# Two W2 chunks ahead of W1 in the load queue, and a router on four column quarters

### What does this kernel compute?

```python
x = x + gnn(layernorm(x), edge_index, edge_type, ...)     # ends with  out @ wo.T + bo
xf = layernorm(x)
logits = xf @ Wr + br                                     # (96, 8): the router
topv, _ = lax.top_k(logits, 2)
masked = jnp.where(logits >= topv[:, 1:2], logits, -jnp.inf)
weights = jax.nn.softmax(masked, axis=-1)
h = gelu(einsum('td,edh->eth', xf, W1) + b1[:, None, :])  # W1: (8, 1024, 128)
expert_out = einsum('eth,ehd->etd', h, W2) + b2[:, None, :]   # W2: (8, 128, 1024)
x = x + einsum('etd,te->td', expert_out, weights)
```

### What does the change do?

The load order puts W2's first two chunks ahead of W1 (positions 28 and 29) and its third between W1's second and third. Both early W2 chunks are split by ScalarE and VectorE before the residual; the split of W2's third chunk now stands on VectorE behind `hidden(1)`, the one of the fourth at the end, and the split of the bias b2 moves behind `hidden(0)`. The router's weights become the stationary operand, padded with zeros to 32 columns, and the tokens move. Eight matmuls go to four quarters of the output partitions; ScalarE copies the result, and one more matmul inside W1's second chunk adds up the four quarters (`fold`) and turns the result to tokens by experts. GpSimd prepares the padded weights and `fold`. TensorE's order of work is otherwise the same. `done_count` replaces `last_chunk_of(...) + 1` in the waits (left out below), because chunks are no longer multiplied in the order in which they are loaded.

```diff
+QUARTER = P // 4
...
-ORDER += [(m, i) for m in (WIV, WO, W1, W2) for i in range(CPM)]
+ORDER += [(m, i) for m in (WIV, WO) for i in range(CPM)]
+ORDER += [(W2, 0), (W2, 1), (W1, 0), (W1, 1), (W2, 2), (W1, 2), (W1, 3), (W2, 3)]
+
+MULTIPLIED = [c for c in range(CHUNKS) if ORDER[c][0] != W2] + [c for c in range(CHUNKS) if ORDER[c][0] == W2]
...
+        wr_wide = sb("wr_wide", [P, KT, QUARTER])
+        fold = sb("fold", [P, EXPERTS])
...
+        logitT = scratch[:, P:P + N]
...
+        def done_count(m, h):
+
+            return MULTIPLIED.index(last_chunk_of(m, h)) + 1
...
+            pool.memset(wr_wide[:, :, :], 0.0).then_inc(pool_step, 1)
+            pool.tensor_tensor(fold[:, :], ident[:, 0:EXPERTS], ident[:, QUARTER:QUARTER + EXPERTS], ALU.add)\
+                .then_inc(pool_step, 1)
+            for j in (2, 3):
+                pool.wait_ge(pool_step, 6 + j)
+                last = pool.tensor_tensor(fold[:, :], fold[:, :], ident[:, QUARTER * j:QUARTER * j + EXPERTS], ALU.add)
+                last.then_inc(pool_step if j == 2 else fold_ready, 1)
...
+            pool.wait_ge(cols_landed, 16)
+            pool.wait_ge(pool_step, 9)
+            pool.tensor_copy(wr_wide[:, :, 0:EXPERTS], wr[:, :, :]).then_inc(wr_ready, 1)
...
             act.copy(b2_stack, b2_sb).then_inc(b2_hi, 1)
+            split_hi(28)
+            split_hi(29)
             split_hi(32)
-            split_hi(33)
             act.wait_ge(x1_centered, 4)
             act.activation(x1_sq[:, :, :], x1c[:, :, :], ACT.Square).then_inc(x1_squared, 1)
-            split_hi(34)
+            act.wait_ge(router_done, 1)
+            act.copy(logitT[:, :], aux[0][:, 0:N]).then_inc(logitT_out, 1)
...
-            dve.wait_ge(low_rows_ready, 1)
-            dve.wait_ge(b2_hi, 1)
-            dve.scalar_tensor_tensor(b2_stack, b2_stack.bitcast(F32), low_rows[STACK_ROWS, :], b2_sb,
-                                     ALU.mult, ALU.add).then_inc(b2_split, 1)
-            split_lo(32)
+            split_lo(28)
+            split_lo(29)
...
-            split_lo(33)
...
-                then(dve.scalar_tensor_tensor(logit[:, :], aux[0][0:N, 0:EXPERTS], rstd_n[:, 1:2], br_sb[:, :],
+                then(dve.scalar_tensor_tensor(logit[:, :], aux[0][0:N, 128:128 + EXPERTS], rstd_n[:, 1:2], br_sb[:, :],
...
             hidden(0)
-            split_lo(34)
+            dve.wait_ge(low_rows_ready, 1)
+            dve.wait_ge(b2_hi, 1)
+            dve.scalar_tensor_tensor(b2_stack, b2_stack.bitcast(F32), low_rows[STACK_ROWS, :], b2_sb,
+                                     ALU.mult, ALU.add).then_inc(b2_split, 1)
             weigh(0)
             hidden_lo(0)
             hidden(1)
-            split_lo(35)
+            split_lo(32)
             weigh(1)
             hidden_lo(1)
+            split_lo(35)
...
-            quad_chunk(28, quad_places(w1_bank[0]), x1c, ready_x1)
+            quad_chunk(30, quad_places(w1_bank[0]), x1c, ready_x1)
             pe.wait_ge(x1_sums, 1)
             nc.tensor.matmul(stat[0:N, 128:129], part[:, 0], mean_w[:, 0:1], start=True, stop=True)\
                 .then_inc(x1_var_done, 1)
+            pe.wait_ge(wr_ready, 1)
             for kt in range(KT):
-                last = nc.tensor.matmul(aux[0][0:N, 0:EXPERTS], x1c[:, kt], wr[:, kt], start=(kt == 0), stop=(kt == KT - 1))
-            last.then_inc(logits_done, 1)
-            quad_chunk(29, quad_places(w1_bank[0]), x1c, ready_x1)
+                j = QUARTER * (kt % 4)
+                last = nc.tensor.matmul(aux[0][j:j + QUARTER, 0:N], wr_wide[:, kt], x1c[:, kt], start=(kt < 4),
+                                        stop=(kt >= 4))
+            last.then_inc(router_done, 1)
+
+            def sum_logits(t, last):
+                if t == 1:
+                    pe.wait_ge(fold_ready, 1)
+                    pe.wait_ge(logitT_out, 1)
+                    nc.tensor.matmul(aux[0][0:N, 128:128 + EXPERTS], logitT[:, :], fold[:, :], start=True, stop=True)\
+                        .then_inc(logits_done, 1)
+
+            quad_chunk(31, quad_places(w1_bank[0]), x1c, ready_x1, after_tile=sum_logits)
             pe.wait_ge(x1_rdiag, 1)
             strips(stat, 256, ones, rdiag[:, 1], True, True).then_inc(x1_rstd_done, 1)
-            quad_chunk(30, quad_places(w1_bank[1]), x1c)
+            quad_chunk(33, quad_places(w1_bank[1]), x1c)
...
-            quad_chunk(31, quad_places(w1_bank[1]), x1c)
+            quad_chunk(34, quad_places(w1_bank[1]), x1c)
...
-                split_chunk(32 + 2 * half, h_hi, h_lo, w2_bank)
+                split_chunk((28, 32)[half], h_hi, h_lo, w2_bank)
                 for quarter in W2_QUARTERS:
-                    split_chunk(33 + 2 * half, h_hi, h_lo, *quarter)
+                    split_chunk((29, 35)[half], h_hi, h_lo, *quarter)
```

More of the change, by code:

```diff
@@ L246, in gnn_ffn_kernel @@
         x1_rstd_done = sem("x1_rstd_done")
+        wr_ready = sem("wr_ready")
+        fold_ready = sem("fold_ready")
+        router_done = sem("router_done")
+        logitT_out = sem("logitT_out")
         logits_done = sem("logits_done")
@@ L406, in value_rows @@
             def value_rows(h):
-                act.wait_ge(chunk_done, last_chunk_of(WV, h) + 1)
+                act.wait_ge(chunk_done, done_count(WV, h))
                 act.activation(cut(nat, h), stat[0:N, :], ACT.Copy, scale=rstd_n[:, 0:1]).then_inc(v_nat, 1)
@@ L425, in v2n_copy @@
             def v2n_copy(h):
-                act.wait_ge(chunk_done, last_chunk_of(WIV, h) + 1)
+                act.wait_ge(chunk_done, done_count(WIV, h))
                 act.copy(v2n[:, 8 * h:8 * h + 8], iv_bank[h][0:N, :].rearrange("p (h d) -> p h d", h=8))\
@@ L528, in evacuate @@
                 else:
-                    dve.wait_ge(chunk_done, last_chunk_of(m, i) + 1)
+                    dve.wait_ge(chunk_done, done_count(m, i))
                     to, count = quad(k, i), KG
@@ L689, in _ @@
             dve.wait_ge(xb_ready, 1)
-            residual(chunk_done, last_chunk_of(WO, 0) + 1, 0, 4, tiles(acc[0], 4))
+            residual(chunk_done, done_count(WO, 0), 0, 4, tiles(acc[0], 4))
             residual(tile_done, 1, 4, 6, tiles(acc[1], 2))
             residual(tile_done, 2, 6, 7, tiles(aux[0], 1))
-            residual(chunk_done, last_chunk_of(WO, 1) + 1, 7, 8, tiles(aux[2], 1))
+            residual(chunk_done, done_count(WO, 1), 7, 8, tiles(aux[2], 1))
             dve.wait_ge(x1_ready, 4)
@@ L738, in hidden @@
             def hidden(h):
-                dve.wait_ge(chunk_done, last_chunk_of(W1, h) + 1)
+                dve.wait_ge(chunk_done, done_count(W1, h))
                 dve.tensor_tensor(quad(hid, h), tiles(w1_bank[h], KG), of_token(rstd[:, 1], KG), ALU.mult)\
```

### What did one profiled run look like?

One profiled execution on the slowest core, in us unless ns is written; L12 is line 12 of the kernel. 1 busy time (PEld: TensorE's weight loads), 2 busy tenths in 40 slices (PEclk: granted clock), 3 DMA queues, 4 the chain that ended last, 5 costly groups with the idle time before them and its releaser, 6 DMA issues.

```text
span 134.2 us, 4262 instructions
## 1 busy us (share of the span) xinstructions
PE 123.7 (92%) x1920; PEld 105.2 (78%) x1920; DVE 73.5 (55%) x156; ACT 48.3 (36%) x87; POOL 17.0 (13%) x46
## 2 busy tenths in 40 slices
PE   6999989999999999999999999994199989999992
PEld 2499966997898599789967768994198979877881
DVE  0645949966037823448789970400903949767031
ACT  3040055060733023049992845105600704492000
POOL 7206089940000000000000000000000010000000
PEclk9999999999999999999999999999757999999999
DMA  4999999999999999999999999999500000000012
GB/s 151 398 420 414 422 422 418 418 381 396 413 423 415 422 418 427 420 420 415 418 413 427 420 324 358 420 418 418 237 27 0 0 5 5 0 0 5 0 32 85
DMA packets 6421, 39.00 MB, mean 291 GB/s; under 512 B 1210, under 2 KB 1674, under 8 KB 1796
## 3 DMA queue, kind: packets, MB, share of 16 engines
q1 hardware_dynamic: 6100, 38.49, 70.8%
q10 hardware_dynamic: 304, 0.25, 0.6%
HBM read 38.34 MB, written 0.39 MB: 289 GB/s over the span
## 4 chain that ended last, share of the span: by engine, by line
PE 46%; DMA 36%; DVE 10%; ACT 3%; issue 2%; SPq 0%; DVEq 0%
DMA ring<-weights 36%; PE acc L779 24%; DVE w_lo L602 7%; ACT w_hi L398 3%; PE stat L779 2%; PE aux L840 2%; PE aux L842 2%; PE aux L841 2%; PE aux L779 2%; PE stat L840 2%; PE stat L842 1%; PE stat L841 1%; PE aux L1022 1%; DVE part L701 1%; PE aux L1009 1%
## 5 line engine op out<-in xcount | busy, mean ns | idle before, releaser
L779 PE MATMUL acc<-k,ring 128*64 128x96 f32 x704 | 30.8, 247 | 0.0
L779 PEld LDWEIGHTS acc<-k,ring 128*64 128x64 f32 x704 | 29.5, 137 | 1.2 <-issue 0.7
L602 DVE TENSOR_TENSOR w_lo<-ring,w_hi 128x2048 fp32r<-128x2048 f32 x10 | 22.8, 2285 | 7.6 <-ACT w_hi L398 7.6
L398 ACT CAST w_hi<-ring 128x2048 fp32r<-128x2048 f32 x10 | 18.8, 1898 | 18.4 <-DMA ring<-weights 18.4
L779 PE MATMUL acc<-q,ring 128*64 128x96 f32 x512 | 22.4, 247 | 0.0
L779 PEld LDWEIGHTS acc<-q,ring 128*64 128x64 f32 x512 | 21.3, 137 | 1.0 <-issue 0.8
L779 PEld LDWEIGHTS acc<-xc,ring 128*64 128x64 f32 x256 | 10.7, 137 | 1.6 <-DMA ring<-weights 1.6
L779 PE MATMUL acc<-xc,ring 128*64 128x96 f32 x256 | 11.4, 247 | 0.5 <-DMA ring<-weights 0.3
L378 POOL TENSOR_SCALAR hot<-scratch,ecol_f,code 128x96 bf16<-128x96 f32 x12 | 11.1, 942 | 3.8 <-DVE code L546 3.8
L383 POOL TENSOR_TENSOR rstd_n<-rscr_n,mhalf 96x1 f32<-96x1 f32 x1 | 0.6, 570 | 80.3 <-DVE rscr_n L704 80.3
L403 ACT CAST w_hi<-ring 128x512 fp32r<-128x512 f32 x8 | 4.4, 616 | 16.0 <-DMA ring<-weights 16.0
(11 more groups left out here) (177 smaller groups left out, 173.5 us busy)
## 6 DMA issues: line engine op xcount, KB each, us to landing
ring<-weights SPq DMA_DIRECT2D x36, 1024.0 KB, 18.9
x_sb<-xT SPq DMA_DIRECT2D x1, 240.0 KB, 2.9
out<-v2n_all SPq DMA_DIRECT2D x1, 192.0 KB, 2.1
out<-v2n_all SPq DMA_DIRECT2D x2, 96.0 KB, 1.7
x_sb<-xT ACTq DMA_DIRECT2D x1, 144.0 KB, 3.1
b_all<-b ACTq DMA_DIRECT2D x3, 32.0 KB
cols_sb<-cols SPq DMA_DIRECT2D x1, 56.0 KB, 7.4
ecol<-edge_cols SPq DMA_DIRECT2D x1, 18.0 KB, 8.6
```

The source lines that it names most:

```text
L398: act.copy(w_hi[:, parts_of(c)], ring[:, c % RING]).then_inc(hi_done, 1)
L602: dve.tensor_tensor(w_lo[:, parts_of(c)], ring[:, c % RING], w_hi[:, parts_of(c)].bitcast(F32), ALU.subtract).then_inc(lo_done, 1)
L779: last = nc.tensor.matmul(to[j:j + STRIP, first:first + N], w[:, j:j + STRIP], rhs, start=start, stop=stop)
```

### How fast was the old version?

| | |
|---|---|
| time, median of 3 runs | 134.71 us (134.41 to 136.02) |
| the profiled execution's own time | 135.94 us |
| its span in the profile | 134.2 us |
| TensorE (PE) busy | 123.7 us, 92% |
| VectorE (DVE) busy | 73.5 us, 55% |
| ScalarE (ACT) busy | 48.3 us, 36% |
| GpSimd (POOL) busy | 17.0 us, 13% |
| DMA | 39.00 MB, mean 291 GB/s |
| chain that ended last | PE 46%, DMA 36%, DVE 10%, ACT 3% |
| granted TensorE clock, mean | 0.975 |

### What happened to the run time?

The edit saved 5.8% of the run time.

The changed kernel took 127.31 us (median of four runs, 126.99 to 128.28). The kernel before took 135.37 us in the runs it is compared with (134.41 to 136.33). The ratio is 0.9416, 95% interval 0.9321 to 0.9512: faster by 8.06 us between the medians. Ratios leave out every run that took over 1.5% more than the fastest of the same kernel. The profiled execution took 126.99 us with a span of 125.1 us; that of before took 135.94 us with 134.2 us.

What follows compares the result with a forecast made beforehand. TensorE was taken to be held by the order of VectorE's list; 4.7 + 2.6 + 0.6 + 0.45 is 8.4 us, all on TensorE's path, taking 134.7 to 126.3 us, with a range of 125.0 to 128.6.

Steps and rivals of the forecast that it cites:

- The gap: TensorE's idle time before the residual, behind the first W2 chunk's split: the whole 4.7 us should go.
- The early splits: High and low splits of the two early W2 chunks, ahead of the residual: end near 90.9, ahead of TensorE.
- The half clock: TensorE's work behind the idle time, 3.00 us at 0.50 and 4.50 at 0.74: takes about 1.5 and 3.3, saving 2.6.
- The wait for the sum of squares: TensorE's 0.64 us wait goes, as the second split no longer stands ahead of that sum.
- The router: Router's 1.50 us on TensorE, put at half on quarters, less about 0.3 for the adding matmul: 0.45 us net.
- The gates and the late splits: Gate chain starts about 1.7 us later, should end inside W1's third chunk; later W2 splits end before TensorE asks.

### Why was the prediction right?

The forecast was 126.3 us (125.0 to 128.6), faster; the measured time is 127.31 us, 8.06 us below the kernel before.

**The main cause.** The gain comes from what stands ahead of the residual additions in VectorE's list, and from when it is loaded. Before, the low split of a W2 chunk stood there and waited for a load that landed at 92.2 us; TensorE, ready at the same time, idled 4.70 us and then ran at half clock. The change loads two W2 chunks earlier, so that what stands ahead of the residual is ready in time. Shown by putting one split of a late chunk back ahead of the residual, with load order and router left changed: 134.5 us, with a gap of 4.72 us and the granted clock at 0.50 behind it. With the new order of loads and splits but the old router it took 127.93 us.

**The gap, forecast 4.7 us.** The stretch that holds it shrank by 4.87 us. The early splits ended at 90.2, forecast 90.9 (this execution was 0.56 us ahead before the change acts), and the residual then waited 0.29 us for TensorE.

**The half clock, forecast 2.6 us.** The forecast's own rows give 2.67 (7.50 us less 1.50 and 3.33). The stretch from the mean of x1 to W1 shrank by 2.49 us, from 7.60 to 5.11, with the granted clock at 1.00 instead of 0.50 and 0.74. That this is the idle gap's doing was assumed in the forecast. It was shown by filling the gap with added matmuls and taking the short wait at the variance away: the residual came as late as before, the clock stayed at 1.00, and the kernel took 132.89 us against 135.35. The Trainium skill, page "TensorE: Matmul & The Clock Gate", section "What's actually happening", says that the gate has two states, 1.2 GHz by default and 2.4 GHz once TensorE is active; the granted 0.50 behind the gap and 1.00 with the gap filled agree.

**The wait for the sum of squares, forecast 0.6 us.** It went, since the second split no longer stands ahead of that sum: the stretch from W1's first chunk to the variance shrank by 0.72 us.

**The router, forecast 0.45 us net.** Variance and router fell by 0.89 us, and the adding matmul put 0.41 us back into W1's second chunk: 0.48 us net. That the net figure is so close is partly luck: the forecast took the saving at 0.75 us and the adding matmul at 0.3, and the two misses offset each other. Against the new order with the old router (127.93 us) the medians are 0.62 us apart, but the ranges overlap. The Trainium skill, page "TensorEngine Tiling (Array Packing)", section "Key Properties", says that a change of tiling mode drains TensorE. The trace fits it but doesn't isolate it: the new matmul has weights of 96 columns between groups with weights of 64, shows 0.34 us itself, and lengthens the stretch by 0.41.

**The gates and the late splits.** Forecast: the gate chain starts about 1.7 us later and still ends inside W1's third chunk. It started 1.84 us into W1's second chunk (0.11 before) and ended at 105.3, ahead of TensorE's transpose at 106.1. The last two low splits ended at 112.7 and 116.6, ahead of the W2 matmuls that use them (116.8 and 119.6), and nothing behind W1's third chunk became longer (19.17 us against 19.18).

**What was off: the base, and the size of the clock term.** The forecast took 8.4 us, read from a profiled execution of 135.94 us at a mean clock of 0.975, off a median of 134.71 us. Executions of the kernel before come in two kinds: at 0.987 they took 134.2 to 134.99 us, at 0.975 up to 136.33, with medians 1.1 us apart. The mean clock says that the quicker kind lost less to half clock, so 2.6 us is too much for it; no trace of that kind exists, and its own loss is not shown. Between the traces, the stretches from Wo's third chunk on fell by 8.57 us. Between the medians the gain was 8.06 us, and the sum ended 1.0 us under the measured time.

### What carries over to other kernels?

Where an engine runs its list in order, an instruction also waits for what those ahead of it wait for: here one late split held up the residual and cost 7.2 us. Before work that others need at once, put only what is ready by then, and read from the trace which load each such instruction needs and when it lands. When preparatory work must move, first look for idle time of the engine that does it, then order the loads so that the work can fall there; with both splits behind the residual but loaded late, the gap came back 2.80 us long at the next step and the gain was 2.8 us instead of 8. An idle gap of TensorE can cost more than its length: here 4.7 us of waiting brought another 2.5 us of half clock, so both terms belong in the sum, and the clock term is best read from several executions.

### What was not expected of the hardware?

The granted clock was lost in places far milder than the long gap. With added matmuls filling that gap, one of four executions had a mean clock of 1.000 (132.66 us) and three 0.987 (134.80 to 135.18). One of the three was traced: behind a wait of 0.66 us and 1.50 us of router matmuls of 8 columns, W1's second chunk took 4.30 us instead of 2.86, with the granted clock at 0.71 from 107 to 110 us. In the same trace an idle time of 0.84 us ahead of the mean of x1, with matmuls of 96 columns behind it, left the clock at 1.00. The same router without the wait went with a mean clock of 0.999 or 1.000 in all eight executions of two kernels. In the trace of the kernel before, the same wait and router stood behind a stretch of half clock, and there the clock stayed at 1.00. Why these differ, and why one execution kept the clock, is open.
